# Turning attention probabilities and MLP rows on TensorE in place of DMA transposes

## What was changed

Stage A: the rounding, the subtraction and the DMA transpose of the probabilities go. New fills P0 to P31 turn the float32 probabilities of a unit by four TensorE transposes into one of the three rotating banks; ScalarE copies the high float16 part from the bank and VectorE subtracts the low part from it. The lists of the steps are written anew. Stage B: the normalised rows, still float32, are turned by eight TensorE transposes a tile and copied by ScalarE; the sums and the two float16 parts are made from the turned rows, at later steps of the tile before. In the first tile of stage B the order of the weight preparation changes.

```diff
-FILL[0] = ["split0", "split1"]
-FILL[2] = ["K1"]
-FILL[3] = ["zq", "dR", "aT0"]
...
+FILL[0] = ["<K1", "split0", "K1"]
+FILL[1] = ["P0", "split1"]
+FILL[3] = ["P1", "P2"]
...
+FILL[14] = ["P12", "P13", "P14", "P15", "zv1", "zT0", "zT1"]
...
+FILL[31] = ["dB", "<Q1", "P29", "P30", "Q1", "P31"]
...
-                    sp.dma_start_transpose(pT[:, p % SLOTS].rearrange("p u c q -> p (u c) q"),
-                                           prob_s[:, p % SLOTS].rearrange("p u v n -> p (u v n)")
-                                           ).then_inc(p_turned[p % SLOTS], 16)
...
+            def probs_turn(b, name):
+                u, bank = int(name[1:]), bank_of(name)
+                bank_free(b, name)
+                pe.wait_ge(s_exp, b * UNITS + u + 1)
+                for t in range(TB):
+                    mm = pe.transpose(bank[:, t * P:(t + 1) * P], prob[:, u // 2 % SLOTS, u % 2, t * P:(t + 1) * P], idn[:])
+                mm.then_inc(filled, 1)
...
+            def probs_high(b, name):
...
+                act.activation(pT[:, p % SLOTS, u % 2, 0:TB], bank_of(name)[:, :].rearrange("p (t q) -> p t q", t=TB),
+                               ACT.Copy).then_inc(hi_ready, 1)
...
+            def probs_low(b, name):
...
+                dve.tensor_tensor(part[:, TB:2 * TB], bank_of(name)[:, :].rearrange("p (t q) -> p t q", t=TB),
+                                  part[:, 0:TB], ALU.subtract).then_inc(drained, 1)
...
-                    sp.dma_start_transpose(hT[:, t % 2, v], h16[:, v].rearrange("p o n -> p (o n)")
-                                           ).then_inc(turned, 16)
...
+            def turn(n, k):
+                i = TURNS[k]
...
+                for c in range(2):
+                    mm = pe.transpose(turn_part(n, k)[:, c * P:(c + 1) * P], mid[:, i, c * P:(c + 1) * P], idn[:])
+                mm.then_inc(turn_filled, 1)
...
+            def mid_copy(n, k):
...
+                act.activation(mid_t[:, TURNS[k]], turn_part(n, k), ACT.Copy).then_inc(mid_turned, 1)
+            def direct_round(n, a):
...
+                act.activation(hidden_part(a, 0, False), direct(), ACT.Copy).then_inc(h_hi, 1)
...
-                    if j == 1 and more:
-                        hidden_rest(t + 1)
+                    if more and j == (3 if first else 2):
+                        direct_rest(t + 1, 1 - a)
+                    if j == STEPS - 1 and more:
+                        sums_rest(t + 1, 1 - a)
```

More of the change, by code:

```diff
@@ L62 @@
 FILL = {s: [] for s in range(UNITS)}
-FILL[0] = ["split0", "split1"]
-FILL[2] = ["K1"]
-FILL[3] = ["zq", "dR", "aT0"]
[L66 to L75, removed]
-FILL[15] = ["zS2"]
[L77 to L88, removed]
+FILL[0] = ["<K1", "split0", "K1"]
+FILL[1] = ["P0", "split1"]
+FILL[3] = ["P1", "P2"]
+FILL[4] = ["dR", "zq", "P3"]
+FILL[5] = ["K2", "aT0", "res", "zk"]
+FILL[6] = ["P4", "P5"]
+FILL[7] = ["zS0"]
+FILL[8] = ["zS1", "P6", "V10", "wL", "<o0", "aT1", "o0"]
+FILL[9] = ["P7", "P8"]
+FILL[10] = ["n0"]
+FILL[11] = ["P9", "n1"]
+FILL[12] = ["<o1", "o1", "P10", "dM", "<V11"]
+FILL[13] = ["zv0", "P11", "V11"]
+FILL[14] = ["P12", "P13", "P14", "P15", "zv1", "zT0", "zT1"]
+FILL[15] = ["zS2"]
+FILL[16] = ["zS3", "<zA0"]
+FILL[17] = ["n2", "<K3"]
+FILL[18] = ["n3", "wM", "P16", "K3"]
+FILL[19] = ["zA0", "zT2", "zT3"]
+FILL[20] = ["P17", "P18"]
+FILL[21] = ["cT0", "P19"]
+FILL[22] = ["<zA1", "zA1", "P20", "cT1", "P21", "P22", "P23"]
+FILL[23] = ["lT0", "dS"]
+FILL[24] = ["<V00"]
+FILL[26] = ["P24", "V00"]
+FILL[27] = ["dL", "P25", "lT1"]
+FILL[28] = ["mask", "P26", "<K0", "K0"]
+FILL[29] = ["<Q0", "Q0"]
+FILL[30] = ["P27", "V01", "P28"]
+FILL[31] = ["dB", "<Q1", "P29", "P30", "Q1", "P31"]
 ORDER = [name for s in range(UNITS) for name in FILL[s]]
@@ L93 @@
                                              "V00", "V01") or n.strip("<")[0] in "zncl"}
-USES = [n for n in ORDER if n[0] in "zaoclKQV"]
+USES = [n for n in ORDER if n[0] in "zaoclKQVP"]
 DRAINED = [n for n in USES if n[:2] != "zS"]
@@ L136 @@
 WEIGH_LAG = 2
[L137 to L140, removed]
+LATE = (0, 1, 3, 4, 5, 7, 8, 9, 10, 11, 12, 14, 15, 16, 17, 20, 21, 28)
 SPLIT_BEFORE = ["zk", "zS0", "zv0"]
@@ L364, in turned, with prob_read @@
         def turned(b, p):
[L366 to L402, removed]
+            return drained, at(b - (p < 0), DRAINED, f"P{2 * (p % PAIRS) + 1}")
+        def prob_read(b, p):
+            return filled, at(b - (p < 0), USES, f"P{2 * (p % PAIRS) + 1}")
+        assert UNITS - 1 not in LATE
         def run(engine, step, fill, late=(), rest=None, split_weights=None, value_bias=None, unrolled=False, late_steps=range(UNITS)):
@@ L469, in step @@
             def step(b, s, prev, cur, more):
[L470 to L473, removed]
-                    sp.dma_start_transpose(pT[:, p % SLOTS].rearrange("p u c q -> p (u c) q"),
-                                           prob_s[:, p % SLOTS].rearrange("p u v n -> p (u v n)")
-                                           ).then_inc(p_turned[p % SLOTS], 16)
+                pass
             def fill(name, b, it, prev, more):
@@ L720, in fill @@
                     out(b, it, prev, more, name)
+                elif name[0] == "P":
+                    probs_turn(b, name)
                 elif name.strip("<")[0] == "z":
@@ L814, in soft @@
                                    bias=nmax[:, u:u + 1]).then_inc(s_exp, 1)
+            def probs_high(b, name):
+                u = int(name[1:])
+                p = u // 2
+                act.wait_ge(filled, at(b, USES, name))
+                after(act, av_filled, b * GROUPS_A + p // 2 - 1)
+                act.activation(pT[:, p % SLOTS, u % 2, 0:TB], bank_of(name)[:, :].rearrange("p (t q) -> p t q", t=TB),
+                               ACT.Copy).then_inc(hi_ready, 1)
             def step(b, s, prev, cur, more):
@@ L827, in fill @@
                     out(b, it, more, name)
+                elif name[0] == "P":
+                    probs_high(b, name)
                 elif name[0] == "z" and name in USES:
@@ L931, in out @@
                     dve.tensor_tensor(lat_b[:, qb, :], bank[:, :], lat_b[:, qb, :], ALU.add).then_inc(drained, 1)
+            def probs_low(b, name):
+                u = int(name[1:])
+                part = pT[:, u // 2 % SLOTS, u % 2]
+                dve.wait_ge(hi_ready, at(b, HI_USES, name))
+                dve.tensor_tensor(part[:, TB:2 * TB], bank_of(name)[:, :].rearrange("p (t q) -> p t q", t=TB),
+                                  part[:, 0:TB], ALU.subtract).then_inc(drained, 1)
             def peak(b, p):
@@ L1024, in fill @@
                     reciprocal(b, int(name[1]))
+                elif name[0] == "P":
+                    probs_low(b, name)
                 elif name in OUT and name in USES:
@@ L1094, in step @@
             def step(b, s, prev, cur, more):
-                p = low_step(s)
-                if p is not None and (cur if p >= 0 else prev) and p % CYCLE in LO_ON_POOL:
-                    probs_low(pool, b, p)
+                pass
             def fill(name, b, it, prev, more):
@@ L1133, in stage_b @@
         t_sum = sb("t_sum", [P, 4, C])
-        h16 = sb("h16", [P, 2, 7, C], F16)
+        mid_t = sb("mid_t", [P, 4, C])
         hT = sb("hTc", [P, 2, 2, 14, P], F16)
@@ L1165, in stage_b, with turn_part, hidden_part, direct @@
         PRODUCTS = ((6, 0, 0), (0, 1, 1), (1, 4, 4), (2, 3, 3), (3, 5, 5), (4, 6, 2), (5, 2, 6))
+        TURNS = (1, 2, 0, 3)
+        def turn_part(n, k):
+            return up_ps[:, 2 * k + 1 if isinstance(n, int) and n == 0 else 7]
+        def hidden_part(a, v, sums):
+            parts = hT[:, a, v].rearrange("p o q -> p (o q)")
+            return parts[:, 3 * C:7 * C] if sums else parts[:, 0:3 * C]
+        def direct():
+            return mid_t[:, 1:4].rearrange("p b n -> p (b n)")
+        def summed():
+            return t_sum[:, :].rearrange("p b n -> p (b n)")
+        def turn_steps(first):
+            return (1, 2) if first else (0, 1)
         def spare(w_c):
@@ L1185, in load_mid @@
             def load_mid(t):
-                after(sp, h_lo, t)
+                after(sp, turn_filled, 4 * t)
                 rows = tokens(mid_dram, t)
@@ L1209, in _ @@
             load_blocks(sp, raw1[2], weight_blocks(w1, 2, True), w1_loaded[2])
-            transposes(0)
             sp.wait_ge(w1_lo, 1)
@@ L1221, in _ @@
             for t in range(TILES):
+                if t + 2 < TILES:
+                    load_mid(t + 2)
                 if t:
@@ L1224, in _ @@
                 load_res(t)
[L1225 to L1228, removed]
             store(TILES - 1)
@@ L1233, in _, with turns, up @@
         def _(pe):
-            def up(t, a, j):
+            def turn(n, k):
+                i = TURNS[k]
+                pe.wait_ge(normed, n * 2 + (1 if i in (1, 2) else 2))
+                if not (isinstance(n, int) and n == 0):
+                    pe.wait_ge(mid_turned, 4 * n + k)
+                for c in range(2):
```

(156 more changed lines are left out.)

24 lines of the change are left out of this document (6 added, 18 removed).

## The program it belongs to

```python
# layer 0, per batch
q = einsum('cn,dc->nd', x, Wq) + bq;  k = einsum('cn,dc->dn', ctx, Wk) + bk
v = einsum('cn,dc->dn', ctx, Wv) + bv
lat = einsum('cm,nm->cn', v, softmax(q @ k)) + x
# layer 1, per batch
h = concatenate([ctx, lat])                       # 512 rows
q = (lat @ q_w + q_b);  kmat, v = split(h @ kv_w + kv_b)
attn = softmax(where(mask, q @ kmat / DH, -inf))  # 16 heads x 256 x 512
out = (attn @ v) @ out_w + out_b + lat
out = rmsnorm(out, postnorm_w)
result = gelu(out @ mlp_w1 + mlp_b1) @ mlp_w2 + mlp_b2 + lat
```

## Where the time went without the edit

| | value |
|---|---|
| time, median of three | 2078.95 us |
| profiled execution | 2080.94 us, span 2079.1 us |
| busy over the span | TensorE 86%, VectorE 69%, ScalarE 57%, GpSimd 53% |
| 500 to 1000 us (stage A), busy of 500 | TensorE 455.30, VectorE 372.19, ScalarE 322.98, GpSimd 303.12; granted clock 0.98 |
| 1700 to 2079 us (stage B), busy of 379 | TensorE 339.89, VectorE 234.42, ScalarE 171.42, GpSimd 151.32; granted clock 0.98 |
| GpSimd's low parts of probabilities | 192 of 2268 ns |
| ScalarE's roundings of probabilities | 192 of 1058 ns |

### Profiler output for the unedited kernel

One profiled execution on the slowest core, in us unless ns is written; L12 is line 12 of the kernel. 1 busy time (PEld: TensorE's weight loads), 2 busy tenths in 40 slices (PEclk: granted clock), 3 DMA queues, 4 the chain that ended last, 5 costly groups with the idle time before them and its releaser, 6 DMA issues. The chain is left out here.

```text
span 2079.1 us, 52640 instructions
## 1 busy us (share of the span) xinstructions
PE 1797.3 (86%) x20879; PEld 1643.9 (79%) x20879; DVE 1424.4 (69%) x2051; ACT 1176.8 (57%) x1866; POOL 1110.4 (53%) x835
## 2 busy tenths in 40 slices
PE   5889989989999999999999898346999899899997
PEld 4788878878888888888888787246888888898887
DVE  4577777777777777777777777456666566656665
ACT  3566666666666666666666666344444444444443
POOL 1466656656656566566556555476334433443342
PEclk8999999999999999999999999678999999999999
DMA  3375675565555555655656658631231223122310
GB/s 117 97 152 138 141 169 132 144 163 137 141 149 144 151 141 146 157 141 137 158 126 155 156 129 180 170 109 27 60 88 50 50 58 89 50 49 50 95 43 31
DMA packets 644045, 240.26 MB, mean 116 GB/s; under 512 B 595473, under 2 KB 608209, under 8 KB 643921
## 3 DMA queue, kind: packets, MB, share of 16 engines
q1 hardware_dynamic: 643920, 238.42, 46.1%
HBM read 64.31 MB, written 25.17 MB: 43 GB/s over the span
## 5 line engine op out<-in xcount | busy, mean ns | idle before, releaser
L398 POOL TENSOR_TENSOR prob_s<-prob,prob_s 128x1024 f16<-128x1024 f32 x192 | 433.3, 2268 | 223.5 <-ACT prob_s L392 218.7
L813 ACT ACTIVATE prob<-bank_s,nmax 128x512 f32<-128x512 f32 x512 | 320.4, 687 | 227.0 <-DVE nmax L936 225.2
L1245 PE MATMUL up_ps<-hTc,w_c 128*128 128x128 f16 x5376 | 330.0, 226 | 115.9 <-DVE u L1414 78.8
L1245 PEld LDWEIGHTS up_ps<-hTc,w_c 128*128 128x128 f16 x5376 | 320.9, 101 | 128.0 <-issue 80.1
L936 DVE TENSOR_REDUCE nmax<-bank_s 128x2 f32<-128x1024 f32 x256 | 307.3, 1217 | 87.9 <-PE bank_s L680 85.1
L1261 PE MATMUL down_ps<-w_c,g 128*128 128x256 f16 x2688 | 305.3, 273 | 6.4 <-DVE g L1429 5.0
L1261 PEld LDWEIGHTS down_ps<-w_c,g 128*128 128x128 f16 x2688 | 260.7, 98 | 38.0 <-DVE g L1429 5.7
L1526 POOL TENSOR_TENSOR g_sum<-g 128x256 f32<-128x256 f32 x64 | 53.7, 838 | 377.3 <-DVE g L1429 369.5
L1314 ACT ACTIVATE g<-u,b1c,up_inv 128x256 f32<-128x256 f32 x256 | 132.8, 589 | 181.4 <-DVE u L1414 181.3
L392 ACT ACTIVATE prob_s<-prob 128x1024 f16<-128x1024 f32 x192 | 202.7, 1058 | 1.6
L1409 DVE TENSOR_TENSOR u<-first_up,up_ps 128x512 f32<-128x512 f32 x64 | 43.8, 684 | 222.1 <-ACT first_up L1301 165.7
(11 more groups left out here) (214 smaller groups left out, 4418.0 us busy)
## 6 DMA issues: line engine op xcount, KB each, us to landing
inputs<-in_ctx_in SPq DMA_DIRECT2D x16, 512.0 KB, 4.0
inputs<-in_x SPq DMA_DIRECT2D x16, 512.0 KB, 4.7
lat_scratch<-lat SPq DMA_DIRECT2D x16, 512.0 KB, 2.7
w_part<-in_w SPq DMA_DIRECT2D x16, 512.0 KB, 4.0
lat_b<-lat_scratch SPq DMA_DIRECT2D x16, 512.0 KB, 4.0
mid_scratch<-lat_b SPq DMA_DIRECT2D x16, 512.0 KB, 3.2
mid<-mid_scratch SPq DMA_DIRECT2D x32, 256.0 KB, 3.7
w_odd<-lat_scratch SPq DMA_DIRECT2D x16, 512.0 KB, 3.9
```

The lines of the kernel that those rows point to most:

```text
L398: engine.tensor_tensor(prob_s[:, p % SLOTS, :, 1, :], prob[:, p % SLOTS], prob_s[:, p % SLOTS, :, 0, :], ALU.subtract).then_inc(low_at(b, ...
L813: act.activation(prob[:, p % SLOTS, i, :], bank_s[:, u % G, :], ACT.Exp, bias=nmax[:, u:u + 1]).then_inc(s_exp, 1)
L1245: mm = pe.matmul(up_ps[:, pos, i * P:(i + 1) * P], w1_c[:, j, wp, wo, m:m + P], hT[:, a, hp, 2 * ho + c, :], start=(n == 0 and c == 0), st ...
```

## Forecast, written ahead of the run

The prediction took TensorE to bound both long stages. Its terms summed as 2079 + 154 (attention) - 25 (MLP) = 2208 us; it predicted 2205 us, range 2120 to 2290, with 0.89 for slower by over 0.3%.

## Timing with the edit

The kernel now needs 11.8% more time.

The changed kernel takes 2322.4 us (median of four, 2321.3 to 2323.08), the kernel before 2077.57 us on the same occasions. The ratio is 1.1176, with a 95% interval of 1.1157 to 1.1195: about 245 us slower. The prediction was 2205 us, with 2120 to 2290.

The account below looks back on a forecast made before the run.

Parts of the forecast that it names:

- TensorE bounds the attention stage: Attention stage: TensorE busy 455.3 of 500 us, a batch 78.4 us with about 7 us idle; removing DMA transposes frees little.
- A unit's four transposes cost 0.45 us: Attention stage, TensorE's queue: four more float32 transposes a unit take 0.45 us with their joint, 14.4 us a batch.
- the 154 us: Attention stage: 9.6 us more a batch over 16 batches, +154 us.
- With the drains and the new order the batch becomes 88 us: Attention stage: a batch becomes 86 us if all idle time goes, some 88 us with 2 us of it left.
- Some 2 us of idle time a batch are left: Attention stage: of TensorE's about 7 us idle a batch, 2 us stay; reordering cannot fit 14 us into 7.
- The MLP gains 1.5 us a tile, 25 us in all: MLP stage: transposes add about 1 us a tile, waits for VectorE's sums were 2.7 us; gain about 1.5 us, some -25 us.
- The forecast's strongest way to a faster kernel: Both stages: transposes fill holes almost for free and the MLP loses all its waits, about 2060 us; faster by over 0.3%: 0.08.

## Review

### Why the prediction was right in direction and too low

The changed kernel took 2322.4 us, 245 us more than before, where 2205 us and at most 2290 us had been forecast. **The main cause is the turning that now stands in TensorE's own queue**: with the same number of 128x128 float32 transposes put into the kernel before, nothing to drain behind them and TensorE's loop written out, that kernel took 2244.3 us in place of 2083.5, 161 us more. **The second cause is the jump back of TensorE's longer loop**: with this loop written out and nothing else changed, the changed kernel took 2258.2 us, 64 us less. The two together are 225 of the 245 us. Another 14 us lie between those two written-out kernels (2244.3 and 2258.2 us): the draining of the banks, the new order and the MLP. The last 6 us are the difference between two medians of the kernel before (2077.6 and 2083.5 us).

- *TensorE bounds the attention stage, and DMA transposes end hardly any wait of it, so taking them away frees little.* Right: TensorE was busy 455.3 of 500 us before and 459.7 of 500 us after, though DMA's busy share fell from 0.58 to 0.11, and the first products with the turned probabilities had no wait in these 500 us before the change.
- *A unit's four transposes cost 0.45 us, a batch 14.4 us, of which some 5 us vanish in idle time: net 9.6 us a batch.* The cost was right, 0.45 us of queue time for four turns in the traces, and the net nearly so. In the old kernel with the turns alone and its loop written out, the 15 distances between batches grew by 145.5 us, 9.7 us each, but the first one did not grow (64.7 and 64.5 us); a batch in mid-stage grew from 78.4 to 89.7 us, 11.3 us. Of the 3.1 us that vanish, idle time gave 2.3 us a batch (7.0 to 4.7 us), not 5; the granted clock rose from 0.98 to 1.00, which the forecast did not have. That the sum over the stage, 161 us, came near the 154 us is therefore in part luck.
- *With the drains and the new order the batch becomes 88 us.* Too low by 3 us without the jump: in the changed kernel with its loop written out a batch in mid-stage took 91.1 us, 1.4 us more than with the turns alone. Over all 15 distances the average grew by 10.7 us where 9.6 us had been taken. The cost is not simply TensorE's, though. Leaving out three quarters of the turns in the changed kernel gave nothing (2324.3 us), leaving out three quarters of the copying and subtracting 47 us (2275.3 us), and leaving out both, with the loop written out, 105 us against the written-out kernel (2153.0 us). In the first of these runs TensorE's waits ahead of the turns doubled, from 17.6 to 35.3 us in 500 us: the chain turn, copy, subtract, free bank nearly keeps TensorE's pace. Its granted clock also fell, from 0.98 to 0.94, which by an estimate took a little less of the missing gain than the idle time did.
- *Some 2 us of idle time a batch are left.* This step failed, and it is the one that put the time outside the range: 7.7 us were left. What it missed first is the jump back. Twelve times TensorE stood still for 2.95 to 3.55 us ahead of the first scores of a batch, with no other engine at work for the last 0.9 us and more, and ran at a granted clock of 0.50 to 0.65 in the 4 us behind. The forecast counted instructions as time on the array only and put nothing for a program that has to be fetched; written out, the loop had none of these waits, 64 us came back, and the 2258.2 us lie inside 2120 to 2290. Even so 4.5 us of idle time a batch were left (24.5 of 500 us), mostly waits for a bank ahead of a turn.
- *The MLP gains 1.5 us a tile, 25 us in all.* This step failed: from its first product to the end it took 731.0 us in place of 727.0. Half of the mechanism was there: TensorE's wait for VectorE's sums fell from 18.6 to 2.2 us in 300 us, and the turns took about the 1 us a tile that had been taken (0.22 us a pair, four pairs). What the forecast put at nothing are two waits that came in their place, 7.8 us for the hidden parts and 7.7 us ahead of the turns. So TensorE's idle time fell by 3.0 us in 300 us, 0.4 us a tile, where a gain of 1.5 us beside 1 us of turns needs 2.5 us.
- *Sum of the misses:* 64 us for the jump, 29 us for the MLP (4 in place of -25), and about 20 us in the attention stage beside the jump (242 - 4 - 64 = 174 in place of 154): 113 us, against 114 us between the forecast's sum of 2208 and 2322.

The forecast's strongest way to a faster kernel, transposes that fill holes almost for free, did not occur: of 14.4 us a batch in mid-stage 11.3 us came out as a longer batch.

### What to carry to other kernels

Work moved from DMA transfers that ended hardly any wait to the engine that was already 91% busy was paid for the greater part (11.3 of 14.4 us a batch), whatever it spared the others; count first how much idle time is there to hold it (here 7 us a batch for 14 us of work, and only 2.3 us of them were filled). Where two paths are close, taking work off one of them may show nothing, as it did here: measure by adding the work alone to the old kernel, too. And when a loop's body grows, look at the first instruction after the jump back and at the instruction queue's packets: writing this loop out was worth 64 us.

### What the runs showed of the hardware that was not expected

- A jump back can wait for instructions. Before, with 800 products in a turn of TensorE's loop, the attention stage ran for 500 us without a packet on the queue q8. With 928 the changed kernel moved 47 there, some nine packets of 16 KB a batch (47 in 5.25 batches), and the old kernel with the added transposes 55. The changed kernel with three quarters of its turns left out, 832 products a turn, still moved 47 and waited at all twelve jumps. Written out, 41 packets came in the same time and nothing waited for them. The Trainium skill ("Runtime: NRT & Kernel Launch", section "Instruction fetch mechanics") says that a taken branch whose target is not in the engine's current window forces a DMA fetch before execution goes on. The trace agrees: 2.95 to 3.55 us at each jump back, none at the first entry of the same loop.
- Some operations of VectorE were longer beside GpSimd's subtractions of probabilities. The mask's operation took 2246 ns before, each time beside one of them, and 283 ns after; the scaling of the outputs took 451 and 293 ns on average. Of its 50 operations before, 34 took about 293 ns, none of them beside such a subtraction, and the six longest, 1129 to 1179 ns, ran wholly beside one. The reductions of the scores from PSUM stayed at 1217 and 1215 ns. These are VectorE's groups of 500 to 1000 us, before and then after; no run isolated the cause.

```profile
L953 DVE TENSOR_TENSOR attn<-o_sum,rec 128x128 f32<-128x128 f32 x50 | 22.5, 451 | 5.7 <-DVE o_sum L946 1.2
...
L887 DVE TENSOR_SCALAR mask_bias<-mask_raw 97x256 fp32r<-97x256 int32 x6 | 13.5, 2246 | 0.0
```

```profile
L944 DVE TENSOR_TENSOR attn<-o_sum,rec 128x128 f32<-128x128 f32 x42 | 12.3, 293 | 4.8 <-DVE o_sum L937 1.0
...
L870 DVE TENSOR_SCALAR mask_bias<-mask_raw 97x256 fp32r<-97x256 int32 x6 | 1.7, 283 | 0.0
```
